# Softmax attention with pairs of value products and maxima over two banks, and gated states laid out by (head, value)

### What is the reference?

```python
scores = jnp.einsum('bhqd,bhkd->bhqk', q, k) / math.sqrt(HEAD_DIM)
attn = jax.nn.softmax(scores, axis=-1)
ctx = jnp.einsum('bhqk,bhkd->bhqd', attn, v)
```

```python
def step(state, inp):
    qt, kt, vt, gt = inp
    gate = jnp.exp(gt)
    state = state * gate[..., None] + vt[..., None] * kt[..., None, :]
    out_t = jnp.einsum('bhvk,bhk->bhv', state, qt)
    return (state, out_t)
```

### Which lines change?

Attention: the maxima are taken over two banks (1024 scores) by one instruction, and `first` holds two such pairs; `second` becomes a ring of three single banks with one exp per 512, the rows go through `second` instead of `first`, `O` has one bank, and exp results have four slots. Value products are issued for two key tiles together, one pair behind the shifted scores, the last pair of a head in the turn after. Two scores of the next head stand ahead of the rows. GpSimd's and SyncE's parts change only in the semaphores they wait on.

Gated states: the rows of a tile are (head, value) and the step runs over the eight keys, so the gate is read from `GT` and the value from one copy for all keys. Queries go to DRAM and come back spread over the values by DMA; GpSimd multiplies them with the state. The carry is read from the state itself, and the keys are summed by a product with the identity. Three weight tiles become smaller or go away. The loop over batches is unrolled.

The diff, cut to its core; from the second part on, the removed lines are left out, since the kernel before is shown above:

```diff
@@ -1278,60 +1278,49 @@
 
 
 
-    BANKS = 2
-    UNITS = 2 * QT
-    STEPS = 3
-    PLAN = [0] * 3 + [1] * UNITS + [0] * 3 + [1, 0]
+    RING = 3
+    SLOTS = 4
     with ExitStack() as stack:
         m = Space(nc, name, stack)
         qs = [m.sb(f"qs{s}", [P, SEQ], BF16) for s in range(2)]
         ks = [m.sb(f"ks{s}", [P, SEQ], BF16) for s in range(2)]
         vs = [m.sb(f"vs{s}", [P, QT * VW + 32 - VW]) for s in range(2)]
-        pt = m.sb("pt", [P, 2, SEQ])
-        mx = m.sb("mx", [P, QT, 2])
-        nm = m.sb("nm", [P, QT])
+        pt = m.sb("pt", [P, SLOTS, SEQ])
+        mx = m.sb("mx", [P, QT])
         d1 = m.sb("d1", [P, QT])
         d2 = m.sb("d2", [P, QT])
         mp = m.sb("mp", [P, QT, PARTS], BF16)
         out = m.sb("out", [P, 2, QUART])
-        first = [m.ps(f"first{k}") for k in range(BANKS)]
-        second = [m.ps(f"second{k}", [P, 2, GRP]) for k in range(2)]
-        O = [m.ps(f"O{k}") for k in range(2)]
+        first = [m.ps(f"first{k}", [P, 2, GRP]) for k in range(2)]
+        second = [m.ps(f"second{k}") for k in range(RING)]
+        O = m.ps("O")
...
+                def scores(n, s, u):
+                    if u == 0:
+                        eng.wait_ge(loaded[s], (n // 2 + 1) * LOADS * 16 if isinstance(n, int) else (n - s) * (LOADS * 8) + LOADS * 16)
+                    if u >= 2:
+                        eng.wait_ge(*m_dve.did(n, f"m{u - 2}"))
+                    elif since(n, 1):
+                        eng.wait_ge(*m_dve.did(n - 1, f"m{QT - 2 + u}"))
                     for half in range(2):
+                        last = nc.tensor.matmul(first[u % 2][:, half], qs[s][0:STACK, u * P:(u + 1) * P], ks[s][0:STACK, half * GRP:(half + 1) * GRP],
+                                                start=True, stop=True)
+                    last.then_inc(*f_pe.does(f"f{u}"))
+
+                def rows(n):
+                    eng.wait_ge(*m_dve.did(n, "p3"))
+                    for half in range(2):
+                        if since(n, 1):
+                            eng.wait_ge(*e_act.did(n - 1, ("e61", "e70")[half]))
                         for t in range(4):
+                            last = nc.tensor.matmul(second[half][SHIFT:SHIFT + PARTS, t * P:(t + 1) * P], mp[:, 4 * half + t, :], eye16[:],
                                                     start=True, stop=True)
+                        last.then_inc(*r_pe.does(f"row{half}"))
+
+                def shifted(n, s, t):
+                    if t == 0:
+                        eng.wait_ge(*r_act.did(n, "row1"))
+                    for half in range(2):
+                        k = 2 * t + half
+                        if k >= 3:
+                            eng.wait_ge(*e_act.did(n, f"e{(k - 3) // 2}{(k - 3) % 2}"))
+                        elif k == 0 and since(n, 1):
+                            eng.wait_ge(*e_act.did(n - 1, "e71"))
+                        nc.tensor.matmul(second[(k + 2) % RING][:], ks[s][0:SHIFT + PARTS, t * P:(t + 1) * P], qs[s][0:SHIFT + PARTS, half * GRP:(half + 1) * GRP],
+                                         start=True, stop=True).then_inc(*s_pe.does(f"s{t}{half}"))
+
+                def values(n, s, p):
+                    eng.wait_ge(*e_act.did(n, f"e{2 * p + 1}1"))
+                    if p == 0:
+                        eng.wait_ge(*pool.did(n, "v"))
+                        if since(n, 1):
+                            eng.wait_ge(*o_dve.did(n - 1, "out"))
+                    for t in (2 * p, 2 * p + 1):
                         for c in range(4):
+                            last = nc.tensor.matmul(O[32 * c:32 * c + 32, 0:QUART], vs[s][:, t * VW:t * VW + 32], pt[:, t % SLOTS, c * QUART:(c + 1) * QUART],
                                                     start=(t == 0), stop=(t == QT - 1))
+                    last.then_inc(*v_pe.does(f"v{p}"))
+
+                def turn(n, s, mx_, wt):
+                    if mx_:
+                        scores(n, s, 0)
+                        scores(n, s, 1)
+                    if wt:
+                        rows(n - 1)
+                    if mx_:
+                        scores(n, s, 2)
                     for t in range(QT):
+                        if wt:
+                            shifted(n - 1, 1 - s, t)
+                            if t == 0 and since(n, 2):
+                                values(n - 2, s, QT // 2 - 1)
+                            elif t and t % 2 == 0:
+                                values(n - 1, 1 - s, t // 2 - 1)
+                        if mx_ and t + 3 < QT:
+                            scores(n, s, t + 3)
+                    if not mx_:
+                        values(n - 1, 1 - s, QT // 2 - 1)
+                run(eng, turn)
 
             @block.scalar
             def _(eng):
                 nc.scalar.preload_act_table_set("exp_and_others")
                 eng.wait_ge(ready, 8)
+
+                def turn(n, s, mx_, wt):
+                    if not wt:
+                        return
+                    w, sw = n - 1, 1 - s
                     for half in range(2):
+                        eng.wait_ge(*r_pe.did(w, f"row{half}"))
+                        if since(w, 2):
+                            eng.wait_ge(*s_pe.did(w - 2, f"s{QT - 1}1"))
+                        nc.scalar.activation(qs[sw][SHIFT:SHIFT + PARTS, half * GRP:(half + 1) * GRP], second[half][SHIFT:SHIFT + PARTS, :],
+                                             ACT.Copy).then_inc(*r_act.does(f"row{half}"))
+                    for t in range(QT):
+                        for half in range(2):
+                            eng.wait_ge(*s_pe.did(w, f"s{t}{half}"))
+                            if t >= SLOTS:
+                                eng.wait_ge(*v_pe.did(w, f"v{(t - SLOTS) // 2}"))
+                            elif since(w, 1):
+                                eng.wait_ge(*v_pe.did(w - 1, f"v{(t + SLOTS) // 2}"))
+                            nc.scalar.activation(pt[:, t % SLOTS, half * GRP:(half + 1) * GRP], second[(2 * t + half + 2) % RING][:], ACT.Exp,
+                                                 scale=float(AD) ** -0.5).then_inc(*e_act.does(f"e{t}{half}"))
+                run(eng, turn)
 
             @block.vector
             def _(eng):
+                def copy(n, s):
+                    eng.wait_ge(*v_pe.did(n, f"v{QT // 2 - 1}"))
+                    if since(n, 2):
+                        eng.wait_ge(stored[s], (n - s) * 32)
+                    nc.vector.tensor_copy(out[:, s], O[:, 0:QUART]).then_inc(*o_dve.does("out"))
+
+                def turn(n, s, mx_, wt):
+                    for u in range(QT):
+                        if mx_:
+                            eng.wait_ge(*f_pe.did(n, f"f{u}"))
+                            nc.vector.tensor_reduce(mx[:, u:u + 1], first[u % 2][:].rearrange("p a b -> p (a b)"), AX, ALU.max).then_inc(*m_dve.does(f"m{u}"))
+                        if u == 1 and since(n, 2):
+                            copy(n - 2, s)
+                    if not mx_:
+                        copy(n - 1, 1 - s)
+                        return
 
                     def small(ins, name_):
+                        ins.then_inc(*m_dve.does(name_))
+                        eng.wait_ge(*m_dve.did(n, name_))
+                    eng.wait_ge(*m_dve.did(n, f"m{QT - 1}"))
+                    if since(n, 1):
+                        eng.wait_ge(*r_pe.did(n - 1, "row1"))
+
+                    small(nc.vector.tensor_scalar(mp[:, :, 0], mx[:], -1.0, None, ALU.mult), "p1")
+                    small(nc.vector.scalar_tensor_tensor(d1[:], mx[:], -1.0, mp[:, :, 0], ALU.mult, ALU.subtract), "d1")
                     small(nc.vector.tensor_copy(mp[:, :, 1], d1[:]), "p2")
                     small(nc.vector.tensor_tensor(d2[:], d1[:], mp[:, :, 1], ALU.subtract), "d2")
                     small(nc.vector.tensor_copy(mp[:, :, 2], d2[:]), "p3")
+                run(eng, turn)
 
...
-def gla_states(nc, name, XN, GT, OT, wq, wk, wv, pick, fold):
+def gla_states(nc, name, XN, GT, OT, wq, wk, wv, eye, q_dram):
+
+
+
+    PAIRS = GROUPS * LD
+    AHEAD = 3
     with ExitStack() as stack:
         m = Space(nc, name, stack)
+        v_sb = m.sb("v", [P, 2, GRP])
+        q_sb = m.sb("q", [P, 2, GRP])
+        qr = m.sb("qr", [P, 2, LD, GRP])
+        kv = m.sb("kv", [P, 3, GRP])
+        st = m.sb("st", [P, 2, LD, GRP])
+        y = m.sb("y", [P, 4, GRP])
+        V, Q = m.ps("V"), m.ps("Q")
+        K = [m.ps(f"K{k}") for k in range(4)]
         out = [m.ps(f"out{s}") for s in range(2)]
+        v_done, q_done, k_done, sum_done = (m.sem(n) for n in "v_done q_done k_done sum_done".split())
+        v_copied, q_copied, o_copied = (m.sem(n) for n in "v_copied q_copied o_copied".split())
+        kv_done, st_done, y_done = (m.sem(n) for n in "kv_done st_done y_done".split())
+        q_stored, q_spread = ([m.sem(f"{n}{s}") for s in range(2)] for n in ("q_stored", "q_spread"))
 
         with nc.Block() as block:
```

(201 more changed lines are left out.)

73 lines of the change are left out of this document (3 added, 70 removed).

### Where does the old version spend its time?

One profiled execution on the slowest core, in us unless ns is written; L12 is line 12 of the kernel. 1 busy time (PEld: TensorE's weight loads), 2 busy tenths in 40 slices (PEclk: granted clock), 3 DMA queues, 4 the chain that ended last, 5 costly groups with the idle time before them and its releaser, 6 DMA issues. The chain is left out here.

```text
span 5886.8 us, 90491 instructions
## 1 busy us (share of the span) xinstructions
PE 4536.0 (77%) x27891; PEld 3015.0 (51%) x27891; DVE 3021.5 (51%) x6165; ACT 2182.0 (37%) x3399; POOL 1894.9 (32%) x1798
## 2 busy tenths in 40 slices
PE   5999999999999986578888887999822215644995
PEld 2888888888888863222222222666510104531432
DVE  4555555555555556467767764211267531225662
ACT  4443443443443432445555553333322202213114
POOL 1766666666666621400000000000033245452000
PEclk6999999999999997779999997899855558986997
DMA  1000000000000000200000001000000005651000
GB/s 42 1 1 1 1 1 1 1 1 1 1 1 1 1 1 6 91 23 20 20 20 19 20 20 27 1 0 0 3 0 0 9 6 158 186 129 32 0 0 18
DMA packets 143445, 128.00 MB, mean 22 GB/s; under 512 B 26376, under 2 KB 127536, under 8 KB 142704
## 3 DMA queue, kind: packets, MB, share of 16 engines
q1 hardware_dynamic: 130944, 105.67, 6.2%
q0 software_dynamic: 8192, 12.63, 1.1%
q10 hardware_dynamic: 4080, 6.31, 0.3%
HBM read 100.84 MB, written 23.69 MB: 21 GB/s over the span
## 5 line engine op out<-in xcount | busy, mean ns | idle before, releaser
L1478 DVE TENSOR_REDUCE l1h_mx<-l1h_first 128x1 f32<-128x512 f32 x1024 | 661.6, 686 | 185.9 <-PE l1h_first L1394 184.7
L1468 ACT ACTIVATE l1h_pt<-l1h_second 128x1024 f32<-128x1024 f32 x512 | 521.7, 1023 | 414.7 <-PE l1h_second L1426 413.0
L780 POOL TENSOR_TENSOR l0s_Al<-l0s_An,l0e_level 128x512 f32<-128x512 f32 x448 | 576.3, 1303 | 170.8 <-DVE l0s_An L666 122.3
L683 DVE TENSOR_TENSOR l0s_W<-l0s_B,net_eye 128x512 f32<-128x512 f32 x384 | 262.0, 688 | 622.0 <-PE l0s_B L426 622.0
L1394 PE MATMUL l1h_first<-l1h_ks,l1h_qs 72*128 72x512 bf16 x1024 | 388.3, 402 | 43.5 <-DMA l1h_ks<-attn_k 31.8
L426 PEld LDWEIGHTS l0s_B<-l0s_U,l0s_Al 128*128 128x128 f32 x3072 | 373.0, 193 | 81.6 <-issue 81.6
L605 ACT ACTIVATE l0s_U<-l0s_C 128x512 f32<-128x512 f32 x384 | 229.3, 597 | 487.4 <-PE l0s_C L426 487.4
L426 PE MATMUL l0s_B<-l0s_U,l0s_Al 128*128 128x128 f32 x3072 | 374.7, 275 | 0.8 <-DVE l0s_U L683 0.8
L426 PE MATMUL l0s_C<-l0s_W,l0s_T 128*128 128x128 f32 x2560 | 347.5, 279 | 28.0 <-DVE l0s_W L683 23.4
L1415 PE MATMUL l1h_O<-l1h_pt,l1h_vs 128*32 128x256 f32 x4096 | 359.9, 421 | 6.9 <-ACT l1h_pt L1468 6.2
L1380 POOL COPY l1h_vs<-l_Vh 128x72 f32 (+1 forms) x64 | 15.5, 243 | 1046.0 <-PE l1h_O L1415 1046.0
(11 more groups left out here) (546 smaller groups left out, 8800.4 us busy)
## 6 DMA issues: line engine op xcount, KB each, us to landing
l2e_w<-in_sparse_w SPq DMA_DIRECT2D x256, 128.0 KB, 2.3
l2e_wo<-in_sparse_wo SPq DMA_DIRECT2D x128, 128.0 KB, 2.8
l1h_qs<-attn_q SPq DMA_DIRECT2D x192, 48.0 KB
l1h_ks<-attn_k SPq DMA_DIRECT2D x192, 48.0 KB
sparse_y<-l2e_y SPq DMA_DIRECT2D x128, 64.0 KB, 1.9
attn_k<-l1p_part SPq DMA_DIRECT2D x40, 128.0 KB, 2.3
attn_ctx<-l1h_out SPq DMA_DIRECT2D x256, 9.0 KB
attn_q<-l1p_part SPq DMA_DIRECT2D x24, 128.0 KB, 2.3
```

Source lines behind the costliest of these rows:

```text
L683: nc.vector.tensor_tensor(dst[:, hs[j], :], bank(B[j]), over_heads(masks["eye"][:], 4), ALU.add).then_inc(*dve_main.does(f"w{l}{j}"))
L780: nc.gpsimd.tensor_tensor(Al[l % 2][:, hs[j], :], An[s][:, hs[j], :], over_heads(masks["level"][:, l * P:(l + 1) * P], 4), ALU.mult).then_ ...
L1468: nc.scalar.activation(pt[:, t % 2].rearrange("p (a b) -> p a b", a=2), second[t % 2][:], ACT.Exp, scale=float(AD) ** -0.5).then_inc(*b_ac ...
L1478: nc.vector.tensor_reduce(mx[:, u // 2, u % 2:u % 2 + 1], first[u % BANKS][:], AX, ALU.max).then_inc(*a_dve.does(f"m{u}"))
```

### What were the times without the change?

| what | value |
|---|---|
| median of 3 runs | 5888.75 us (5887.36 to 5890.92) |
| profiled execution | 5888.65 us, its span 5886.8 us |
| PE busy | 4536.0 us (77%) |
| DVE busy | 3021.5 us (51%) |
| ACT busy | 2182.0 us (37%) |
| POOL busy | 1894.9 us (32%) |

### What did the forecast say?

It saw no engine full in the attention, where engines wait on TensorE's order and the serial head end, and TensorE bounding the gated states; 5889 - 180 - 137 - 4 = 5568 us, range 5500 to 5650.

### What happened to the run time?

Slower: a run takes 3.8% more time than it did.

The changed kernel took 6114.36 us (median, 6112.69 to 6117.2) against 5889.84 us of the kernel before on the same chip: ratio 1.038, interval 1.0362 to 1.0398, so 225 us slower. The two stages moved in opposite directions.

The account below looks back on a forecast made before the run.

Parts of the forecast that it names:

- the serial way at a head's end: Attention: maxima, small operations, rows, copy, first shifted score keep TensorE and ScalarE waiting; the change was to drop it from the path.
- from 16.9 to 13.8 us: Attention, per head: 16.9 us (1079/64) before, 13.8 us estimated after; about 180 us saved.
- ScalarE 10.7 us: Attention, per head: sixteen 512-wide exponentials, 9.6 us, together with two row copies of about 0.5 us.
- five waits of 0.7: Attention, per head: 0.7 us of waiting estimated in each of four pairs and at the head's start.
- The prediction's way to a slower kernel: Attention and states: heads stretch to 19 us, states stay at 282 us, about 6020 us; chance of slower 0.04.
- ScalarE's extra fixed cost: Attention, slower case: exponentials cut in two (0.597 us per 512, 1.023 per 1024) help stretch a head to 19 us.
- a ring of score banks drained by the value products: Attention, slower case: each value pair, about 1.1 us, drains a ring covering 1.2 us, helping stretch a head to 19 us.
- the spread of the queries: Gated states, slower case: spreading 2 MB a group limits the states to the old 282 us.
- 2.0 us a step: Gated states: 64 steps at 2.0 us, from TensorE 1.94 and VectorE 1.91 us; stage 145 us, about 137 saved.
- the first spread of the queries: Gated states, stage start: first spread of the queries through DRAM, about 15 us within the stage's 145.
- the scan: Gated states, VectorE: 1.22 us a step, with the product's 0.69 making 1.91 us.
- -4 (weight loading): Gated states: some weight loading saved, entered as 4 us in the sum.

### Why was the prediction wrong?

- **Main cause.** The change set the next head's scores directly behind the last shifted scores (the scores with the maximum taken off), and those are what frees the slot, one of two buffers for a head's queries and keys, that the loads for the scores after must fill. So six loads, 4.3 us from the first issue to the first product (3009.41 to 3013.68), lie bare at every head, and TensorE then runs for about 6 or 12 us of a 22 us head at the half clock. With a third slot for queries and keys, and all the change's other parts kept, the kernel took 5624.52 us instead of 6114.36. With TensorE kept busy by unused products during the wait it took 5914.45. So 290 us are the wait itself and 200 us the half clock behind it. The order alone was no remedy: with two slots and the scores moved back behind the value products left over from the head before, the loads were waited for no more, but the kernel took 6218.91 us, with other waits of about 2 us and a clock of 0.66; which of the two cost how much was not separated.
- **The step that failed.** The prediction said that the serial way at a head's end (maxima, small operations, rows, copy, first shifted score) drops off the path because the next scores stand ahead of the rows, and took a head from 16.9 to 13.8 us, some 180 us saved. Its sum for a head has 0.7 us of waiting at the head's start, and no term for what the scores themselves wait for, the loads; measured, these cost 4.5 us of waiting and 3.1 us of half clock a head. In the kernel before, the loads were issued at 2949.81 to 2951.50 us and the scores stood at 2953.87: the serial way was also the cover for the loads. The scores there waited 31.8 us in all for the keys, 19.9 of it once at the start; the other 12 us, in 26 short waits, were a small sign that the cover was only just long enough. The end of the old slot's use and the place of its next use, in the code, were the plain one. The measured attention grew from 1088 to 1421 us.
- **What held in the attention.** The estimate of a head by operations came close: 13.8 us forecast, 14.3 measured once a third slot covered the loads. That is in part luck. The prediction's own terms (ScalarE 10.7 us, and five waits of 0.7) add up to 14.2, not 13.8, and 64 heads of 13.8 us would save 196 us, not 180. Measured, ScalarE was busy for only 9.5 us a head (610.77 over 64) and idle for 4.8 where 3.5 had been reckoned, with gaps of 0.81 to 0.93 us where the next shifted scores stand behind a pair of value tiles on TensorE; the two misses nearly cancel. The attention then took 931 us, 157 less than before.
- **The other side.** The prediction's way to a slower kernel, at about 6020 us, was ScalarE's extra fixed cost, a ring of score banks drained by the value products, and the spread of the queries. The time came out on that side, but not that way: the run with the third slot keeps all of them and is 4.5% faster than the kernel before.
- **Gated states.** Forecast: 2.0 us a step, 145 us for the stage, 137 saved. Measured: 176 us, and with the new states beside the old attention the kernel took 5778.52 us, 109 less than before. TensorE was no longer the limit (142 of 176 us busy), and the first spread of the queries cost what was forecast: GpSimd began 16.3 us after the first product (5766.24 to 5782.52), against 15 estimated. The term that was mis-sized is the scan: 1.22 to 1.28 us in the kernel before and 1.22 in the first steps, 1.92 us once GpSimd multiplies at the same time. A step is 2.42 us, and 64 times 0.42 are 27 us, most of the 31 missing. The Trainium skill, page "SBUF — State Buffer", section "Who interferes with whom", says that a VectorE instruction with two inputs in SBUF contends with a GpSimd instruction that reads SBUF, over a pair of ports that acts as an exclusive lock. The trace agrees nearly: a GpSimd product from 5840.54 to 5841.81 and a scan of 1.22 us behind it would end at 5843.03; the scan ended at 5842.88. Two scans that start later within a product come out 0.13 and 0.14 us under the same sum (1.78 and 1.63 us, where the rest of the product and 1.22 make 1.91 and 1.77). The scan before the change read its gate from PSUM and GpSimd was idle. No run took GpSimd's product away, so this cause is read from the trace alone.
- **Sum.** Forecast -180 (attention) -137 (states) -4 (weight loading) = -321 us; measured +333 and -109 in the two stages, which is +224 against 225 us by the times.

### What carries over to other kernels?

When work of the next tile is pulled ahead to close a serial gap, look up which instruction frees the buffer that this work loads into: if the two become neighbours, the gap was the load's cover, and two buffers no longer hide it. Pull ahead and add a slot together (here 225 us slower without the slot, 263 us faster with it, both with the new gated states, which are worth 109 us). A wait of some microseconds on TensorE is to be priced twice, by its length and by the clock behind it (here 290 and 200 us), and a product moved to GpSimd also by what it does to VectorE's scans beside it (here 1.92 us instead of 1.22).

### What did the hardware show that was not expected?

A wait of 4.5 us a head cost another 3.1 us a head by the granted clock: 0.50 for about 6 or 12 us behind it, and 0.99 throughout when products whose results nobody reads filled the same wait. Waits that were each shorter did not go with a higher clock: in the run with the order put back, TensorE waited for no loads after the start, but twice at nearly every head, for about 2.1 us and for 1.2 to 1.8 us. Behind one of 1.83 us, two score products took 1.03 us, where four take 1.03 us in the run with the third slot, and the stage's clock was 0.66. What lowered it there was not tested, and the kernel before waited 1.7 us at each head for the same last steps of the maxima with a clock of 0.92. In the run with the third slot no product of TensorE waits more than 0.8 us in the heads looked at, and the clock was 0.99.
